# Moving one product within the MLP steps of a four-layer graph network: W3 two units ahead, between the turn and the first FFN product

### Which function is being tuned?

```python
msg_sum = jax.ops.segment_sum(h_message, tgt_idx, num_segments=n)   # h_message = h @ W3 + b3
dh = msg_sum / cnt[:, None]
h_V = _layernorm(h_V + dh, g1, beta1)
dh = jax.nn.relu(h_V @ Wd1 + bd1) @ Wd2 + bd2
h_V = _layernorm(h_V + dh, g2, beta2)
# outside: x = _layernorm(x + h_V), and then layer four:
h1 = jax.ops.segment_sum(edge_val[:, None] * x[edge_dst], edge_src, num_segments=n)
```

### What does the change do?

The W3 product of unit n+1 no longer opens step n on TensorE. In its place the W3 product of unit n+2 stands in step n after the turn of unit n, ahead of src_alone and of the hidden products. For unit 2 it stands after the first hidden products, ahead of the first second-FFN product. VectorE's and ScalarE's programs are the same as before, and so are the waits of the product itself.

```diff
             hidden_product(0)
+            mean_product(2)
             ffn(0)
...
             def mlp_step(n):
 
-                if blocks_in(n + 1):
-                    mean_product(n + 1)
                 t = n - LAG
                 if 0 <= t < MIXED:
                     dst_alone(t)
                 if blocks_in(n):
                     turn_input(n)
+                if blocks_in(n + 2):
+                    mean_product(n + 2)
                 if 0 <= t < MIXED:
                     src_alone(t)
                 if blocks_in(n):
                     hidden_product(n)
                 if 0 <= t < MIXED:
                     last_rows(t // 4, (t // 2) % 2, t % 2, t, t % 2, 4)
                 if blocks_in(n):
                     ffn(n)
                 if 0 <= t < MIXED:
                     last_merge(t, t % 2, 5)
```

### Where does the old version spend its time?

The page is one execution under the profiler, slowest core; times in us unless marked ns, Lnnn a source line. Parts: engine busy times, 40 slices in busy tenths (PEclk is TensorE's granted clock), DMA queues, the critical chain, the costliest instruction groups (busy, mean ns, idle before and its releaser), DMA issues.

```text
span 6073.7 us, 84560 instructions
## 1 busy us (share of the span) xinstructions
PE 3893.0 (64%) x19716; PEld 3156.1 (52%) x19716; DVE 2965.1 (49%) x6798; ACT 1055.5 (17%) x3224; POOL 4467.5 (74%) x4182
## 2 busy tenths in 40 slices
PE   3344334666656555555557999999876666666664
PEld 3333334566656543333346777777654444444443
DVE  6555556555555555555565555555651111111114
ACT  2222223100000010000003111111352222222222
POOL 7777776677777767777774777777358888888884
PEclk7556666656565666555568999999975555555557
DMA  5222122212111222221224555555245555555555
GB/s 161 52 53 53 52 53 60 53 52 52 51 52 52 59 59 53 53 53 53 53 60 126 158 158 157 158 157 157 69 72 70 72 72 70 70 70 72 72 70 104
DMA packets 553910, 484.96 MB, mean 80 GB/s; under 512 B 101177, under 2 KB 480441, under 8 KB 553858
## 3 DMA queue, kind: packets, MB, share of 16 engines
q0 software_dynamic: 226304, 272.90, 23.7%
q1 hardware_dynamic: 321170, 208.24, 12.0%
q10 hardware_dynamic: 6384, 3.21, 0.2%
HBM read 399.56 MB, written 84.39 MB: 80 GB/s over the span
## 4 chain that ended last, share of the span: by engine, by line
DMA 34%; POOL 27%; PE 16%; issue 15%; DVE 3%; ACT 3%; ACTq 1%; DVEq 0%; POOLq 0%; SPq 0%
POOL space L562 23%; DMA sums<-R,RX 17%; DMA space<-table,IX 8%; PE ps L1490 8%; DMA space<-table_p,IX 4%; DMA space<-in_x,IX 4%; POOL sums L601 4%; ACT space L649 2%; PE ps L1627 1%; PE ps L1636 1%; PE ps L1617 1%; DVE acc L1027 1%; PE ps L1668 1%; PE ps L1679 1%; PE ps L1610 1%
## 5 line engine op out<-in xcount | busy, mean ns | idle before, releaser
L562 POOL DMA_INDIRECT space<-table,IX x1664 | 1584.0, 952 | 574.9 <-issue 513.2
L1490 PE MATMUL ps<-space 128*128 128x128 f32 x4992 | 1140.3, 421 | 1088.2 <-ACT space L649 556.5
L1490 PEld LDWEIGHTS ps<-space 128*128 128x128 f32 x4992 | 1066.1, 324 | 1156.7 <-issue 864.0
L601 POOL DMA_INDIRECT sums<-R,RX x832 | 1294.5, 1556 | 389.0 <-issue 173.5
L1027 DVE TENSOR_TENSOR acc<-acc,ps 128x128 f32 x2496 | 715.9, 287 | 897.1 <-PE ps L1490 638.7
L562 POOL DMA_INDIRECT space<-table_p,IX x832 | 787.4, 946 | 310.6 <-issue 246.8
L562 POOL DMA_INDIRECT space<-in_x,IX x832 | 789.1, 948 | 258.7 <-issue 252.3
L1753 PE MATMUL ps<-Mw,ET 128*128 128x128 f32 x1664 | 420.8, 433 | 474.0 <-ACT Mw L854 469.9
L1386 DVE TENSOR_TENSOR ET<-ps,srcF 128x512 f32<-128x512 f32 x196 | 135.5, 691 | 1113.2 <-PE ps L1753 1113.2
L1753 PEld LDWEIGHTS ps<-Mw,ET 128*128 128x128 f32 x1664 | 362.3, 321 | 531.2 <-ACT Mw L854 398.2
L627 ACT COPY IX<-srcI 128x8 int32 (+1 forms) x418 | 81.3, 195 | 2718.4 <-DMA space<-table,IX 1978.2
(11 more groups left out here) (214 smaller groups left out, 5136.7 us busy)
## 6 DMA issues: line engine op xcount, KB each, us to landing
space<-in_edge_attr_t SPq DMA_DIRECT2D x104, 512.0 KB
space<-table_q SPq DMA_DIRECT2D x832, 64.0 KB
space<-table_x SPq DMA_DIRECT2D x832, 64.0 KB, 2.0
space<-table,IX POOLq DMA_INDIRECT x1664, 2.5
space<-in_x,IX POOLq DMA_INDIRECT x832
space<-table_p,IX POOLq DMA_INDIRECT x832
sums<-R,RX POOLq DMA_INDIRECT x832, 3.3
sums<-zeros SPq DMA_DIRECT2D x30, 320.0 KB
```

The costliest lines, as they stand in the source:

```text
L562: pool.indirect_dma_start(G[b][:, j, :], None, table, bass.IndirectOffsetOnAxis(ap=IX[b][:, j:j + 1].bitcast(u32), axis=0),).then_inc(gath ...
L601: pool.indirect_dma_start(sums_d[table], bass.IndirectOffsetOnAxis(ap=RX[q % 2][:, j:j + 1].bitcast(u32), axis=0), R[q % 2][:, j, :], None ...
L1490: last = mm(bank(2 * b, 2)[:, j * P:(j + 1) * P], rows[:, j, :], O[b][:, j, :], start=True, stop=True)
```

### What were the times without the change?

| what | before |
|---|---|
| median of 3 runs | 6073.89 us |
| profiled execution, its own time | 6075.51 us |
| span of its profile | 6073.7 us |
| TensorE, share of the span busy | 64% |
| VectorE | 49% |
| ScalarE | 17% |
| GpSimd | 74% |
| W3 products, first to last start | 4309.6 to 4464.0 us |
| scatters of layer four (line 601), 832 of 1556 ns | 1294.5 us busy, 389.0 us idle before them |

### Did it help?

New time over old: 0.9981, so close to no change.

The changed kernel took 6065.59 us (median of 15 runs, 6062.47 to 6069.78), the kernel before beside it 6078.18 us (15 runs, 6071.93 to 6082.57): a ratio of 0.9981, 95% interval 0.9974 to 0.9987, 12.6 us by the medians. The profiled execution took 6068.08 us, its span is 6066.2 us.

What follows compares the result with a forecast made beforehand. A ring of waits, with no engine full, was taken to bound the MLP steps. About 5 us plus 8.9 us, together about 14 us, less 1 us, gave 13 us: 6061 us, 8 times in 10 between 6054 and 6070 us.

Steps and rivals of the forecast that it cites:

- An in-order ring sets the pace, and what the steps save reaches the end: MLP steps: no engine is full, VectorE waits for the W3 product, 14.7 us; scatters nearly back to back pass savings on.
- The product fits into TensorE's gap ahead of the hidden products: The 1.06 us product fits TensorE's gap: 1.35 us without a batch, up to 1.9 us with one.
- The forecast's worst case: TensorE's gap already closed in all eleven steps, the FFN held up 1.06 us each: 11.7 us, 6085.6 us.
- About 5 us in the first five steps: Steps without a batch: VectorE's wait itself counted as gain, 1.57 us in one, less in others.
- 1.48 us in each of six steps with a batch, 8.9 us: Steps with a batch: of VectorE's 1.85 us wait, 1.48 us is gained before ScalarE's copy limits.
- The next limiter: Steps with a batch: ScalarE's copy ends at 4394.87 us whatever VectorE does; hidden products cannot start before it.
- 1 us off for gaps where the product does not quite fit: Deduction of 1 us from the summed gain of about 14 us, leaving 13 us.
- the 0.2%: Whole kernel: faster by over 0.2% (12.1 us), chance 0.55; within 0.2%, 0.38; slower by over 0.2%, 0.07.

### Why was the prediction right?

The main cause of the 12.6 us is that VectorE no longer stands still at the start of each step, ahead of the residual, for a W3 product that TensorE had put behind its work of the step before. Before, that wait was 17.1 us in eleven steps of the profile; after, it is gone, and from VectorE's residual of the first unit (0) to the first scatter behind these steps the program takes 169.85 us instead of 183.43 us. A smaller part, read from a few traces, is TensorE's clock, which fell less often.

- *An in-order ring sets the pace, and what the steps save reaches the end.* Right; the forecast counted ten of the eleven waits, 14.7 us. With the product early only for units 2 to 6, that part of the ring got shorter (64.20 to 58.57 us) and the kernel took 6078.60 us against 6085.05 us for the kernel before beside it; early only for units 7 to 12, the other part did (84.96 to 74.20 us), and it took 6074.63 us. From the first scatter behind the steps to the last one the kernel takes 1489.17 us before and 1489.72 us after, so GpSimd hands the gain on. (64.20 and 84.96 us are the kernel before, from the residual of unit 0 to that of unit 6 and from there to unit 12.)
- *The product fits into TensorE's gap ahead of the hidden products.* Right in the steps with a batch: in its new place it waited 0.4 us in all, and TensorE's wait ahead of src_alone fell from 12.3 us to 2.5 us. In three of the four steps without a batch that gap had been only about 0.68 us, too short for 1.06 us, but this cost nothing that the traces show: with the product behind the hidden products the four steps took the same 9.7 and 10.3 us. The forecast's worst case, 1.06 us lost in each of eleven steps, did not come. In the steps with a batch the gap matters: with the product as early but behind the hidden products, they took 0.74 us longer at the same clock (13.21 against 12.47 us).
- *About 5 us in the first five steps.* Right, 5.35 us in the profile. The five waits were 7.2 us together, so they did not all turn into time. Of one of the longest, 2.43 us, the step gained 0.86 us (10.57 to 9.71 us), because VectorE then waits 2.93 us, before 1.39 us, for ScalarE's square root, which stands behind the ReLU of the step before.
- *1.48 us in each of six steps with a batch, 8.9 us.* That the sum came out, 9.48 us, is luck: its term was mis-sized and a second cause made up for it. Comparing steps at full clock, the removed wait is worth 6.2 us, 1.04 us a step: 80.42 us for the six with the old order and the gap filled, 74.20 us with the new order. The next limiter was the right one: the hidden products now start right behind ScalarE's copy. But the 1.48 us from the copy's end to the hidden products were read from a step of the old kernel in which TensorE's clock had already fallen (0.79 granted): its src_alone took 0.60 us there and 0.38 us elsewhere, which pushed the hidden products back. At full clock the same reading gives 1.23 us. And when the hidden products start right behind the copy, ScalarE is still busy normalising, its ReLU comes later, and they take 4.11 us instead of 3.95 us. The forecast also took the copy's end as fixed. In the new order it follows TensorE's merge (last_merge) of the step before, and from one start of the hidden products to the next this ring now takes 12.50 us, 9.62 us on TensorE and 2.88 us on ScalarE.
- *1 us off for gaps where the product does not quite fit.* No trace shows a loss of that kind. What was lost instead stands behind unit 12: from its residual to the first scatter behind the steps the changed kernel took 1.25 us more (35.52 against 34.27 us), most of it in one step (14.83 against 13.90 us, both at 0.88 granted).
- *Not in the prediction: the clock.* Before, two of these six steps ran partly at 1.2 GHz (0.79 and 0.89 granted) and cost 2.9 and 1.6 us more than the 13.5 us of the others; after, one did, and cost 1.3 us. That is the other 3.3 us of the 9.48 us. The old order with the same gaps filled by a repeated product kept the clock at 1.00 in every step and took 80.42 us instead of 84.96 us, though VectorE waited as before. The Trainium skill (TensorE: Matmul & The Clock Gate, Part 1) says that TensorE's clock follows how busy it has lately been; this run agrees, 1.00 in place of 0.79 and 0.89. In the changed kernel, the steps that stayed reduced are those in which the moved product is short or missing: the last unit's takes 0.39 us, and the step behind it has none, with TensorE idle for up to 0.82 and 1.33 us at a time.

Each kernel has one profile here. That the reduced clock comes in the same steps of every execution was not shown, so the split of 6.2 and 3.3 us is that of these traces. Each order of the six steps was traced twice: the old one took 84.96 us and, with the product early only for units 2 to 6, 83.44 us; the new one took 75.48 us and, with it early only for units 7 to 12, 74.20 us with no step reduced. By the pair chosen, the clock's share lies between 1.7 and 4.5 us. The measured time lies within the forecast's range for a slightly different reason than it gave: the ring as foretold, less per step, and the clock on top. The gain stands on the edge of the 0.2% that the forecast thought likelier than not to be passed: 0.21% by the medians, 0.19% by the ratio.

### What carries over to other kernels?

Where an engine that works in order waits at the start of each step for a short product of another one, look for an idle gap of the producer one step earlier and put the product there; count as its gain what the next limiter leaves, not the whole wait. Take that limit from several steps at the same granted clock: the row of a step in which the clock is falling mixes two causes. And a gap of TensorE that looks harmless because something else ends last may still cost, by the clock of the products behind it, as it did in the traces of this case.

### What did the runs show of the hardware?

A stretch of a kernel can get shorter with useless work in it: 80.42 us instead of 84.96 us for six steps, in one trace each (the kernel's time, 0.9982 to 1.0001 of the one before, does not settle it). With the gap of 1.94 us ahead of src_alone cut to 1.05 us by a repeated product, the granted clock was 1.00 in seven steps in a row; with the gap open it was 0.79 and 0.89 in two of the first three and 1.00 in the other four of the first six, and in those two the eight matmuls of the hidden products took 6.66 and 5.57 us instead of 3.95 us. TensorE had stood idle for no more than 1.95 us at a time in the steps around them. Over the traces of five kernels, none of the 16 steps in which a whole W3 product filled the gap was reduced, and four of the 11 steps with the gap of 1.94 us open were. So an open gap did not always bring the clock down, and shorter gaps can come with a fall as well: in the seventh step of the kernel before they were 0.59 and 0.78 us, at 0.88 granted. What decides it in a given step stays open.
